# New orders for all engines of an early-fusion transformer block, eight short TensorE fills, six layer norms on ScalarE

## The chip, the cores and the metric

One Trainium2 chip, all eight cores. Each core computes one of the eight samples of the batch; nothing is exchanged between them. The metric is the device time in microseconds of the slowest core. In the profile PE is TensorE, PEld its weight loads, DVE is VectorE, ACT ScalarE, POOL GpSimd and SP SyncE, whose only work here is to issue DMAs.

## The reference

For one sample, with T = 549 rows (37 of the image: one class token and 36 patches; 512 of text) of D = 256 columns, all in float32:

```python
h = concat([tokens(x), txt])                       # 549 x 256
def attn(x):                                       # 16 heads of 16 rows of the reshaped projections
    q, k, v = ((x @ W + b).reshape(16, 16, 549) for W, b in ...)
    a = softmax(einsum('hdt,hds->hts', k, v) * temperature)
    return einsum('hdt,hts->hds', q, a).reshape(549, 256)
h = h + attn(layernorm(h))
def fp4_linear(x, w):                              # both quantised: blocks of 16, scale = max|x|/6, FP4 grid
    return quant(x) @ quant(w).T
def ffn(x):                                        # 256 -> 704 -> 256
    return fp4_linear(silu(fp4_linear(x, w_gate)) * fp4_linear(x, w_up), w_down)
h = h + ffn(layernorm(h))
```

The reshape takes a head not from 16 columns but from about 34 consecutive rows of the projection. So the first heads to be computed need only the last rows.

## The kernel before, in words

The 549 rows are cut into five tiles; `projected[k]` gives them from the last rows (k = 0) to the first (k = 4, with the image's tokens). For each tile k the first part does: text load (`load_text.k`), layer norm (`a_stats`, `a_mean` and `a_norm` on VectorE, `a_rstd` on GpSimd), transposition on TensorE (`turn_x`), its move out of PSUM on ScalarE (`move_normed`), and the products `proj_kv` and `proj_q`. VectorE adds the bias (`bias_kv`, `bias_q`). Then k and v are split into three bfloat16 terms: `scale_k` (times the temperature), `high` and `middle` on ScalarE, `rest` and `low` on VectorE (with `_dve`) or GpSimd. SyncE stores them (`store_parts.k`, `store_q.k`) to scratch in HBM and reads them back by heads (`load_kv.qi`, `load_q.qi`); `load_kv` is twelve DMA issues. It waits for the parts of all tiles that its heads need.

The 16 heads are worked on in five groups `qi` = 0 to 4 of 2, 4, 4, 4 and 2 heads. The softmax stage is cut into 72 units g; group 0 has units 0 to 8, group 1 has 9 to 26, group 2 has 27 to 44, group 3 has 45 to 62, group 4 has 63 to 71. A unit is two products of TensorE in a pair of PSUM banks (line 984), the negated maximum on VectorE (`neg_max`, line 1156) and the exponential with its sum on ScalarE (`probs`, line 805). `invert.qi.c` takes the inverse sums on VectorE, `scale_q.qi.c` multiplies q by them on GpSimd, and `weigh.qi.c.part` on TensorE (line 997) adds up q times the probabilities. A unit of group qi writes over the probabilities of group qi-1, so ScalarE waits there for that group's `weigh`; stacks are double-buffered, so `load_kv.qi` waits for the units of group qi-2. `move_sums.qi` takes the sums out of PSUM, `store_sums.qi` stores them to HBM, one issue for each head, and `load_attn.k` reads the rows of tile k from there. `residual.k` adds them to the rows (GpSimd, or VectorE with `_dve`).

The last part is, for each tile k: norm (`c_stats`, `c_mean`, `c_rstd`, `c_norm`), quantiser (`x_max`, `x_floor`, `x_inverse`, `x_scale`, `x_norm`, `x_mask_grid`, `x_add_up`, `x_take_off`, `x_quant`), `x_turn`, `move_x`, the products `gate.k.f` and `up.k.f` in two halves f, `silu`, `gated`, the same quantiser on the halves (`h_...`), `h_turn`, `move_h`, `down`, `final`, `store_out`. The three weight matrices go through the quantiser as six chunks (`w_....r`, loads `load_raw.0` to `.2` of 704 KB each) beside the softmax stage and are transposed by `turn_w.n`.

All orders come from one list, `SCHEDULE`. Its entries are pairs of a unit number g and words; the words of g come after unit g, those of -1 ahead of unit 0. Every engine walks the whole list, does the steps that are its own and, on TensorE, VectorE and ScalarE, its part of unit g ahead of the words of g. So each engine is a strict queue, SyncE's DMA issues too: a step that waits holds all that stands behind it on that engine. `step>b` gives the PSUM bank. The semaphore waits are in the steps; the list sets the order only.

Ahead of this order TensorE does eight products of the identity with itself (`warm_up(WARM)`), and two more behind `turn_x.0`.

The parts of the order before that matter here, for SyncE, GpSimd and TensorE (from the list, units left out for SyncE and GpSimd):

```text
SP   ... load_kv.0 load_temps.3 load_q.1 store_parts.1 load_feed.1 load_raw.2 load_kv.1 ... load_kv.2 store_q.4 load_feed.0
     store_sums.0 store_parts.4 load_q.3 load_kv.3 load_feed.3 load_attn.0 load_feed.2 store_sums.1 load_attn.1 load_kv.4 ...
POOL ... scale_q.1.4 low.4 w_norm.2 residual.0 scale_q.2.0 scale_q.2.1 w_quant.2 scale_q.2.2 residual.1 c_rstd.0 ...
PE   ... [35] weigh.1.4.0 [36] weigh.1.4.1 [37] [38] [39] turn_w.1 [40] [41] turn_q.3 [42] [43] turn_w.0 [44] weigh.2.0.0 [45] ...
```

## Time and profile before

| | us |
|---|---|
| median of two runs | 177.57 (176.7 and 178.44) |
| the profiled execution | 176.72 |
| its span on the slowest core, 7 | 174.9 |
| spans of the eight cores | 171.5 to 174.9 |
| busy: PE, DVE, ACT, POOL | 144.1, 131.1, 87.2, 73.7 |

The span runs from the first to the last instruction of a core; the time of the execution is 1.8 us longer. Busy time on PE is modelled and overlaps with its weight loads. Times in the rows below are microseconds from the span's start, on core 7. A row of the timeline has start, duration, engine, line, operation, the program's names for output and inputs, and in brackets the idle time ahead of it with what ended it.

### The profile page before, as it was taken

Reading aid. Unit: us, or ns where it says so; the run is one execution under the profiler, and the core shown is the slowest. Engines: PE = TensorE matmul, PEld = TensorE weight load, DVE = VectorE, ACT = ScalarE, POOL = GpSimd, SP = SyncE. Lnnn points to the kernel's source line nnn. Section 1 sums busy time; section 2 is a strip of 40 time slices with the busy share of each in tenths; the row PEclk is TensorE's granted clock in tenths of the full one; section 3 lists DMA queues with packets and bytes.
Section 4 is the critical chain, followed back from the end, with each engine's and each line's share of the span. In section 5 each row is a group of like instructions: output and inputs, shape, how many; then the busy total and the mean of one; then the engine's idle time right before and its main releaser. Section 6 shows DMA issues by size and latency. Waiting matters only on the chain.

```text
span 174.9 us, 2803 instructions; the slowest of 8 cores (171.5 to 174.9 us)
## 1 busy us (share of the span) xinstructions
PE 144.1 (82%) x810; PEld 67.4 (39%) x810; DVE 131.1 (75%) x292; ACT 87.2 (50%) x216; POOL 73.7 (42%) x125
## 2 busy tenths in 40 slices
...
GB/s 71 209 297 118 141 233 79 180 197 146 142 64 81 115 128 16 33 142 122 119 66 61 2 36 46 14 49 2 0 0 15 31 0 0 2 0 32 13 56 34
DMA packets 13746, 13.52 MB, mean 77 GB/s; under 512 B 2609, under 2 KB 12450, under 8 KB 13731
## 3 DMA queue, kind: packets, MB, share of 16 engines
...
## 4 chain that ended last, share of the span: by engine, by line
PE 31%; DVE 22%; issue 16%; DMA 11%; SPq 8%; POOL 8%; ACT 1%; POOLq 1%; DVEq 0%
DVE neg_max L1156 7%; PE ps L918 6%; PE ps L997 6%; PE ps L984 5%; DMA split_scratch<-kv_parts 5%; PE ps L1050 5%; SPq L605 4%; DMA v_stack<-split_scratch 3%; PE ps L1023 3%; PE ps L871 3%; SPq L610 3%; DVE w_steps L1097 2%; PE ps L906 2%; DMA attn_scratch<-sums 2%; POOL w_scaled L446 2%
## 5 line engine op out<-in xcount | busy, mean ns | idle before, releaser
L805 ACT ACTIVATE probs<-ps,neg_max 128x549 f32<-128x549 f32 x72 | 51.3, 717 | 27.8 <-DVE neg_max L1156 21.5
L1156 DVE TENSOR_REDUCE neg_max<-ps 128x1 f32<-128x549 f32 x72 | 50.0, 715 | 9.2 <-PE ps L984 8.7
L984 PE MATMUL ps<-v_stack,k_stack 96*128 96x37 bf16 (+3 forms) x160 | 32.2, 322 | 13.5 <-DMA v_stack<-split_scratch 8.1
L997 PE MATMUL ps<-probs,q_scaled 128*32 128x293 f32 (+3 forms) x320 | 34.4, 433 | 6.7 <-POOL q_scaled L690 5.9
L1023 PE MATMUL ps<-w_gate_up_t,c_quantised_t 128*128 128x320 f32 (+7 forms) x80 | 26.2, 467 | 0.6 <-ACT probs L805 0.4
L984 PEld LDWEIGHTS ps<-v_stack,k_stack 96*128 96x128 bf16 (+1 forms) x160 | 9.8, 105 | 41.5 <-ACT probs L805 21.4
L918 PE MATMUL ps<-wqkv,a_normed_t 128*112 128x512 f32 (+5 forms) x40 | 17.8, 600 | 0.0
L997 PEld LDWEIGHTS ps<-probs,q_scaled 128*32 128x32 f32 (+1 forms) x320 | 8.6, 111 | 21.4 <-issue 10.2
L1023 PEld LDWEIGHTS ps<-w_gate_up_t,c_quantised_t 128*128 128x128 f32 (+3 forms) x80 | 13.1, 175 | 9.2 <-issue 3.0
L1050 PE MATMUL ps<-w_down_t,h_quantised_t 128*128 128x256 f32 (+7 forms) x60 | 15.3, 390 | 0.0
L805 ACT ACTIVATION_READ_ACCUMULATOR probs<-ps,neg_max 128x1 f32 x72 | 14.2, 197 | 0.0
L690 POOL TENSOR_TENSOR q_scaled<-q_t,z_inv 128x64 f32<-128x64 f32 (+1 forms) x20 | 5.4, 270 | 20.3 <-DVE z_inv L1166 14.4
L524 POOL TENSOR_TENSOR qkv<-qkv,temp_rows 112x256 f32<-112x256 f32 (+2 forms) x4 | 2.9, 734 | 21.2 <-DMA temp_rows<-temp_map_dram 16.6
L1066 DVE BATCH_NORM_STATS2 stats<-h_rows 112x6 f32<-112x256 f32 (+4 forms) x10 | 4.1, 420 | 9.9 <-DMA h_rows<-txt_dram 5.5
L1050 PEld LDWEIGHTS ps<-w_down_t,h_quantised_t 128*128 128x128 f32 (+7 forms) x60 | 9.4, 174 | 4.5 <-issue 3.1
L918 PEld LDWEIGHTS ps<-wqkv,a_normed_t 128*112 128x112 f32 (+2 forms) x40 | 8.0, 211 | 7.7 <-issue 7.0
L1144 DVE TENSOR_TENSOR qkv<-ps,bqkv 112x512 f32<-112x512 f32 (+5 forms) x10 | 5.4, 544 | 6.5 <-PE ps L918 6.5
L454 POOL TENSOR_TENSOR h<-kv_rest,h_small 128x320 f32<-128x320 f32 (+6 forms) x8 | 6.2, 781 | 9.3 <-DVE kv_rest L1097 9.3
L516 POOL TENSOR_TENSOR h_rows<-h_rows,attn_rows 64x256 f32<-64x256 f32 (+3 forms) x4 | 3.5, 877 | 14.8 <-DMA attn_rows<-attn_scratch 14.7
L839 ACT ACTIVATE tok_w_t<-ps 128x320 f32<-128x320 f32 (+7 forms) x10 | 4.3, 462 | 10.5 <-PE ps L1023 10.5
L851 ACT ACTIVATE h_quantised_t<-ps 128x384 f32<-128x384 f32 (+7 forms) x10 | 3.9, 399 | 10.8 <-PE ps L1035 10.6
L454 POOL TENSOR_TENSOR w_raw<-w_steps,w_small 128x704 f32<-128x704 f32 x6 | 8.3, 1384 | 2.2 <-DVE w_steps L1097 2.1
...
## 6 DMA issues: line engine op xcount, KB each, us to landing
...
k_stack<-split_scratch SPq DMA_DIRECT2D x18, 68.6 KB, 4.0
v_stack<-split_scratch SPq DMA_DIRECT2D x18, 68.6 KB, 4.2
...
```

Source lines behind the costliest of these rows:

```text
L454: eng.tensor_tensor(blocks(q.values), blocks(q.steps), spread(q.scale, m, n), ALU.mult).then_inc(q.done, 1)
L605: sp.dma_start(stack[n * DH:(n + count) * DH, 0, j, 0:T], part).then_inc(first_in[j], 16)
L610: sp.dma_start(stack[n * DH:(n + 1) * DH, qi % 2, 0:heads[qi], 0:T], split_heads[2 * m + which, r0:r1, :].rearrange("(j d) t -> d j t", j= ...
L690: pool.tensor_tensor(qs[:, s, c, 0:n_heads, 0:DH], qt[:, s, c, 0:n_heads * DH].rearrange("p (j d) -> p j d", d=DH), rz[:, s, QH * c:QH * c ...
L805: act.activation(pt[:, n, :], ps[:, 2 * BANK * slot_of[g]:2 * BANK * slot_of[g] + T], ACT.Exp, bias=negmax[:, qi % 2, n:n + 1], accum_out= ...
L918: mm = pe.matmul(bank(b, m, 0, c1 - c0), a_xt[:, k % 2, a, 0:m], wqkv[:, a, c0:c1], start=(a == 0), stop=(a == DC - 1))
L984: mm = pe.matmul(bank(2 * slot, rows, s0, s1, base), kstack[:, s, j, t0:t0 + rows], vstack[:, s, j, s0:s1], start=True, stop=True)
L997: mm = pe.matmul(ps[32 * j:32 * j + 32, SUMS + s0:SUMS + s1], qs[lo:lo + k, s, c, j, :], pt[lo:lo + k, n, s0:s1], start=(c == 0), stop=(c ...
L1023: mm = pe.matmul(bank(b, m, 0, c1 - c0), c_xt[:, k % 2, a, 0:m], wgu_t[:, a, w * FF + c0:w * FF + c1], start=(a == 0), stop=(a == DC - 1))
L1050: mm = pe.matmul(bank(b, m, 0, D), c_ht[0:rows, k % 2, a, 0:m], wd_t[0:rows, a, :], start=(a == 0), stop=(a == FC - 1))
L1144: dve.tensor_tensor(qkv[0:m, s, c0:c1], bank(b, m, 0, c1 - c0), bqkv[0:m, c0:c1], ALU.add)\
L1156: dve.tensor_reduce(negmax[:, qi % 2, n:n + 1], ps[:, 2 * BANK * slot:2 * BANK * slot + T], AX_X, ALU.max, negate=True).then_inc(max_done, 1)
```

## The change

The whole `SCHEDULE` is written anew: the same steps in another order on every engine, with other PSUM banks. In it:

- SyncE: `store_sums.0 load_feed.0 load_attn.0` come right behind `load_kv.2` and ahead of `load_kv.3`; `load_raw.2` comes behind `load_kv.1`, `load_raw.0` ahead of `load_wq` and `load_tok`; `load_text.0` is the fourth text load and no longer the first.
- TensorE: eight new steps `warm.n`, each of four products of the identity with itself (`WARM_FILL`), seven ahead of unit 0 and one behind unit 3. A fill waits until its bank is free, and nothing waits for it. `weigh` steps stand between the units at more even distances.
- ScalarE: the layer norm of tiles 1 to 4 of the first part (`a_norm_act`) and of tiles 3 and 4 of the last part (`c_norm_act`), as an Identity activation with the scale `rstd` and the bias `shift` = -mean x rstd. GpSimd computes `shift` with one more instruction (`a_rstd_shift`, `c_rstd_shift`). One of the h quantisers takes its steps on ScalarE (`h_grid`).
- Between VectorE and GpSimd: `low.0`, `low.1`, `rest.0` to GpSimd, `rest.1` to VectorE; for the weight chunks 3 and 5 the addition and subtraction in the quantiser to GpSimd (`w_add_steps`, `w_take_steps`), with a `w_mask` and a `w_steps` on VectorE ahead of them; `h_scale` eight times on GpSimd and not four; `residual.1` on VectorE and `residual.2` on GpSimd.

The same stretches of the order after:

```text
SP   ... load_kv.0 store_parts.1 load_q.1 load_feed.1 load_temps.3 load_kv.1 load_raw.2 ... load_kv.2 store_sums.0 load_feed.0 load_attn.0
     load_q.3 store_parts.4 load_feed.2 load_q.4 store_sums.1 load_feed.3 load_kv.3 load_attn.1 load_kv.4 ...
POOL ... scale_q.1.4 residual.0 c_rstd.0 scale_q.2.0 scale_q.2.1 w_add_steps.3 scale_q.2.2 ...
PE   warm.6 warm.9 bias_map.0 turn_x.0 bias_map.1 proj_kv.0 warm.16 warm.20 turn_x.1 warm.7 proj_q.0 turn_x.2 proj_q.1 turn_x.3 warm.3
     proj_kv.1 proj_kv.2 proj_q.2 tok_product turn_q.0 proj_kv.3 proj_q.3 warm.22 [0] [1] [2] [3] warm.19 turn_x.4 [4] ...
     [35] weigh.1.4.1 turn_w.1 turn_q.3 [36] [37] [38] weigh.2.0.0 [39] [40] [41] weigh.2.0.1 [42] [43] [44] weigh.2.1.0 [45] ...
```

```diff
+WARM_FILL = 4
...
-LN_STATS, LN_MEAN, LN_EPS, LN_RSTD, LN_NORMED = range(1, 6)
+LN_STATS, LN_MEAN, LN_EPS, LN_POWER, LN_READY, LN_NORMED = range(1, 7)
...
 SCHEDULE = [
...
-    (21, "load_q.0"),
...
-    (24, "middle.4 scale_q.2.0 scale_q.2.1 weigh.1.1.1 w_quant.2 w_take_off.1 scale_q.2.2"),
...
+    (25, "store_sums.0 rest.4 w_mask_grid.2 load_feed.0 invert.1.3 scale_q.1.2 middle.4"),
+    (28, "load_attn.0 weigh.1.1.1 low.4 load_q.3 weigh.1.2.0 invert.1.4 scale_q.1.3 store_parts.4 w_mask.3"),
...
+            if name == "warm":
+                b = int(bank_no)
+                bank_at[name, args] = (b, None)
+                before[name, args] = [user[b]]
+                user[b] = None
...
-            def inverse_deviation(ln):
+            def inverse_deviation(ln, shifted=False):
...
+                if shifted:
+                    pool.wait_ge(ln.done, LN_POWER)
+                    pool.tensor_scalar(ln.shift, ln.mean_var[:, 0:1], ln.rstd, -1.0, ALU.mult, ALU.mult)\
+                        .then_inc(ln.done, 1)
...
+            def normed_act(ln):
+
+                act.wait_ge(ln.done, LN_READY)
+                act.activation(ln.out, ln.rows, ACT.Identity, bias=ln.shift, scale=ln.rstd).then_inc(ln.done, 1)
...
+            def warm(n):
+                b = bank_free("warm", n)
+                for _ in range(WARM_FILL):
+                    mm = pe.matmul(bank(b, P, 0, P), ident[:, :], ident[:, :], start=True, stop=True)
+                mm.then_inc(warmed, 1)
```

## Rows read from the trace of the kernel before

**Rows 1.** The cores: span and mean granted TensorE clock.

```profile
core 7: 174.9 us, clock 0.902
```

**Rows 2.** Stretches of core 7: busy us (instructions) by engine, clock, DMA.

```profile
core 7: us, PE busy (x) PEld busy (x) DVE busy (x) ACT busy (x) POOL busy (x), PEclk, DMA share, GB/s
31.70:47.50 15.80, 9.51 (x41) 3.27 (x42) 9.18 (x19) 8.16 (x21) 6.71 (x9) 0.61 0.90 166
...
55.10:85.00 29.90, 23.04 (x186) 8.08 (x182) 28.08 (x53) 27.23 (x71) 10.78 (x16) 0.90 0.59 95
85.00:90.20 5.20, 2.81 (x19) 0.63 (x20) 1.30 (x4) 0.00 (x0) 2.81 (x5) 0.50 0.36 85
...
109.50:133.30 23.80, 22.06 (x132) 9.85 (x124) 21.77 (x58) 13.52 (x30) 13.93 (x25) 1.00 0.04 12
133.30:174.90 41.60, 35.41 (x154) 21.94 (x152) 31.61 (x83) 11.46 (x30) 17.71 (x24) 1.00 0.06 19
```

**Rows 3.** The same for line 805 alone, the exponentials, in two cuts.

```profile
55.10:85.00 29.90, 24.19 (x64) 0.90 0.59 95
90.20:109.50 19.30, 13.65 (x36) 0.93 0.18 40
...
52.00:79.20 27.20, 21.49 (x57) 1.00 0.45 85
79.20:92.80 13.60, 5.93 (x16) 0.50 0.67 100
```

**Rows 4.** Timeline around the hole: SyncE's issues, GpSimd, ScalarE.

```profile
63.52 1.97 SPq L629 DMA_DIRECT2D attn_scratch<-sums  x2
...
82.04 0.45 SPq L644 DMA_DIRECT2D attn_rows<-attn_scratch  x1
...
86.37 0.71 POOL L516 TENSOR_TENSOR h_rows<-h_rows,attn_rows 64x256 f32<-64x256 f32 x1 [12.28 <-DMA attn_rows<-attn_scratch]
...
90.30 0.72 ACT L805 ACTIVATE probs<-ps,neg_max 128x549 f32<-128x549 f32 x1 [5.42 <-PE ps L997]
```

**Rows 5.** Timeline at the start: store_parts.1, load_kv.1, its first product.

```profile
30.89 0.56 SPq L580 DMA_DIRECT2D split_scratch<-kv_parts  x1
...
35.47 0.34 SPq L610 DMA_DIRECT2D k_stack<-split_scratch  x1
...
40.52 0.43 SPq L610 DMA_DIRECT2D v_stack<-split_scratch  x1
...
46.13 1.10 PE L984 MATMUL ps<-v_stack,k_stack 96*128 96x512 bf16 x4 [2.94 <-DMA v_stack<-split_scratch]
```

**Rows 6.** The page, part 6: DMA issues, KB each, median us to landing.

```profile
k_stack<-split_scratch SPq DMA_DIRECT2D x18, 68.6 KB, 4.0
```

**Rows 7.** Timeline: TensorE's first products (WARM), and the first norm.

```profile
1.51 3.78 PE L871 MATMUL ps<-ident 128*128 128x128 f32 x16 [1.51 <-POOL ident L663]
...
6.47 0.38 DVE L1074 TENSOR_SCALAR a_normed<-h_rows,mean_var,rstd 112x256 f32<-112x256 f32 x1
```

**Rows 8.** Stretches ahead of, at, and within the half clock from 79.2 on.

```profile
75.00:79.20 4.20, 2.91 (x26) 1.31 (x19) 4.20 (x8) 3.81 (x11) 0.00 (x0) 1.00 0.52 129
52.00:79.20 27.20, 22.59 (x188) 7.90 (x187) 25.95 (x49) 24.30 (x63) 12.23 (x18) 1.00 0.45 85
79.20:92.80 13.60, 8.97 (x52) 2.78 (x49) 7.06 (x16) 6.69 (x18) 4.75 (x10) 0.50 0.67 100
```

**Rows 9.** Groups of instructions by line and form: count, busy us, mean ns.

```profile
L1097 DVE SCALAR_TENSOR_TENSOR w_steps<-w_steps,w_scaled 128x704 f32<-128x704 f32 x6 | 6.2, 1031 | 0.0
...
L530 POOL TENSOR_TENSOR kv_rest<-qkv,kv_parts 112x512 f32<-112x512 f32 x2 | 2.3, 1154 | 0.0
...
L1074 DVE TENSOR_SCALAR a_normed<-h_rows,mean_var,rstd 112x256 f32<-112x256 f32 x3 | 1.2, 396 | 0.0
...
L1074 DVE TENSOR_SCALAR a_normed<-h_rows,mean_var,rstd 117x256 f32<-117x256 f32 x1 | 1.1, 1082 | 0.0
...
L530 DVE TENSOR_TENSOR kv_rest<-qkv,kv_parts 112x512 f32<-112x512 f32 x1 | 0.7, 692 | 0.4 <-ACT kv_parts L752 0.4
...
L805 ACT ACT_TABLE_LOAD x1 | 1.3, 1283 | 0.0
```

More of the change, by code:

```diff
@@ L47 @@
 TERM_RUNS = [(0, 3), (3, 2), (5, 1)]
-LN_STATS, LN_MEAN, LN_EPS, LN_RSTD, LN_NORMED = range(1, 6)
+LN_STATS, LN_MEAN, LN_EPS, LN_POWER, LN_READY, LN_NORMED = range(1, 7)
 KV_TEMPERED, KV_HIGH, KV_REST, KV_MIDDLE, KV_LOW = range(1, 6)
-Q_SCALED, Q_MASKED, Q_STEPS, Q_SUMMED, Q_ROUNDED, Q_DONE = range(1, 7)
+Q_SCALED, Q_MASKED, Q_RAISED, Q_STEPS, Q_SUMMED, Q_ROUNDED, Q_DONE = range(1, 8)
 Tile = namedtuple("Tile", "i rows first")
-Norm = namedtuple("Norm", "rows stats mean_var var_eps rstd out done")
+Norm = namedtuple("Norm", "rows stats mean_var var_eps rstd shift out done")
 Quantiser = namedtuple("Quantiser", "values scaled steps amax inverse scale scale_set scale_at inverted ready_at done")
 SCHEDULE = [
[10 rows of a table removed]
-    (1, "load_maps"),
[92 rows of a table removed]
[101 rows of a table added]
 ]
@@ L320, in fusion_program @@
         rstd = sb("rstd", [P, 2, TILES, 1])
+        shift = sb("shift", [P, 2, TILES, 1])
         a_xn = sb("a_normed", [P, 2, D])
@@ L402, in norm_of @@
             return Norm(rows_of(t), stats[0:m, which, k, :], mv[0:m, which, k, :], veps[0:m, which, k, :],
-                        rstd[0:m, which, k, :], (c_xn if which else a_xn)[0:m, k % 2, :],
+                        rstd[0:m, which, k, :], shift[0:m, which, k, :],
+                        (c_xn if which else a_xn)[0:m, k % 2, :],
                         (c_done if which else a_done)[k])
@@ L470, in mask_to_grid @@
             eng.tensor_scalar(q.steps.bitcast(U32), q.scaled.bitcast(U32), EXPONENT, GRID_BITS, ALU.bitwise_and,
-                              ALU.bitwise_or).then_inc(q.done, 2)
+                              ALU.bitwise_or).then_inc(q.done, 3)
         def whole_steps(eng, q):
             eng.wait_ge(q.done, Q_MASKED)
-            eng.tensor_scalar(q.steps, q.steps, 1.0, GRID, ALU.max, ALU.mult).then_inc(q.done, 1)
+            eng.tensor_scalar(q.steps, q.steps, 1.0, GRID, ALU.max, ALU.mult).then_inc(q.done, 2)
         def add_steps(eng, q):
```

35 lines of the change are left out of this document (29 added, 6 removed), and 199 rows, old and new, of the table SCHEDULE.

## Prediction

> **What bounds the kernel now.** I read the cores first: core 7 sets the span, 174.9 us [rows 1]. Then I cut that span where the exponentials on ScalarE (line 805, one for each of the 72 units) change their pace, and read the busy times of each piece [rows 2] and the exponentials in it [rows 3].
>
> Four regimes come out. Up to unit 9, at 47.5 us, nothing is full: from 31.7 on VectorE is busy 9.2 of 15.8 us, ScalarE 8.2, and TensorE's 9.5 are at 0.61 of its clock. From 55.1 to 85.0 VectorE is busy 28.1 of 29.9 us and ScalarE 27.2 [rows 2]; a unit passes every 0.93 us (64 records of line 805, two to a unit) [rows 3]. From 85.0 to 90.2 ScalarE does nothing at all and VectorE 1.3 us: a hole in the middle of the stage that is otherwise full. After it 18 units take 19.3 us, 1.07 each [rows 3]. From 109.5 on TensorE is nearly full: 22.1 of 23.8, then 35.4 of 41.6 us [rows 2].
>
> The hole has one cause, and the rows lead to it backwards. The exponential of unit 45 starts at 90.30 after 5.42 us without work, for a product of TensorE. TensorE stands before `weigh.2.0.0`, which wants `scale_q.2.0` of GpSimd; and GpSimd's queue has `residual.0` ahead of that, which stood 12.28 us for `attn_rows`. This load was issued only at 82.04, because on SyncE's queue `load_attn.0` stands behind the twelve issues of `load_kv.3`. The sums it wants were sent off by 65.5 [rows 4].
>
> The start is a chain too. Unit 9 is the first of the second group of heads. Its stacks come from `load_kv.1`, issued from 35.47 to 40.52, behind `store_parts.1` at 30.89 and the 4.5 us until that has landed; TensorE does the first product on them at 46.13, 5.6 us after the last issue [rows 5]. The 704 KB of `load_raw.2` are issued just ahead of these pieces and share their way; pieces of this size landed in 4.0 us at the median over the kernel [rows 6].
>
> **The change part by part.** All figures are against the profiled execution, whose span is 174.9 us and whose time was 176.72, so 1.8 us lie around it.
>
> *SyncE's order.* `store_sums.0`, `load_feed.0`, `load_attn.0` now stand before `load_kv.3`, right behind `load_kv.2`. They can be issued by about unit 20 and need some 7 us for store, landing and load; `residual.0` is wanted by unit 28. The 12.28 us wait of GpSimd goes, and with it ScalarE's 5.42 [rows 4]. What is late next is `load_kv.3`: it is now behind `store_sums.1`, which wants `move_sums.1` after unit 34. From there: about 0.9 us to the sums; four store issues and `load_feed.3`, five issues at the 0.46 that the twelve of `load_kv.1` took each (5.05 over eleven steps [rows 5]), 2.3; twelve more, 5.5; landing 4.0 [rows 6]; together 12.7 us after unit 34. Unit 45 is due eleven units later, 11 x 0.93 = 10.2, and two moves on ScalarE of about half a unit each, so 11.3. That leaves 1.4 us of a new wait, with bounds 0 and 3. Term: -5.4 + 1.4 = **-4.0** (-5.4 to -2.4).
>
> `load_raw.2` moves behind `load_kv.1`: its last piece then lands 4.0 us after its issue and not 5.6, -1.6. `store_parts.1` comes directly behind `load_kv.0`; `low.1`, for which it waits, hangs on `load_temps.1`, which is issued about as late as before. At most 1.4 us earlier, and I take 0.4. Term: **-2.0** (-3.5 to +3, the upper end from the fills).
>
> *Eight fills.* Each is four products of 128x128, eight instructions. The first sixteen such instructions took 3.78 us [rows 7], 0.236 each, so a fill costs 1.9 us at that pace and half of it, 0.95, at twice the clock, an estimate. Two stand before `bias_map.0`. There TensorE would wait: the first norm ran from 6.47 to 6.85 with `load_text.0` issued first [rows 7]; three issues of 0.46 now stand ahead of that load, so it is ready after 8.2; the fills end by 9.1 at the latest (5.3 and two times 1.9). Five stand between there and unit 0, three of them ahead of `proj_q.0`. If the clock has come up by then those three cost 2.9 us, while `scale_k`, `high` and `rest` of tile 0 go on elsewhere, and nothing on the chain; if not, 5.7 us, of which some 3 reach `middle.0`, which on ScalarE stands behind `a_norm_act.3` and `move_normed.1`. That is the +3. The eighth, behind unit 3, lies in a wait for a stack. The sum takes zero for all eight.
>
> *Spacing.* The clock fell to half at 79.2 and came back at 92.8; in the 4.2 us before it fell TensorE was busy 2.9 [rows 8], for units 37 to 44 stood in its order without one `weigh` between them. The new order has a `weigh` after every third unit there. What the half clock cost: the 8 units from 79.2 to 92.8 took 13.6 - 5.4 = 8.2 us, 1.02 each, where those at full clock took 0.95 (57 records in 27.2 us) [rows 3], so 0.5; and the 18 units after the hole, some at half clock, lost 18 x (1.07 - 0.95) = 2.1. Term: **-1.3** (-2.1 to 0), the middle of the two.
>
> *Norms on ScalarE.* Four at the start, two near the end. A norm of 112x256 is 0.40 us on VectorE; the one of 117 rows took 1.08, beside a pass of GpSimd [rows 9]. On ScalarE nothing of this form was run: these two are the bounds, and I take 0.4, off the path because ScalarE is under a quarter busy in the start. GpSimd gets one more small instruction for each. Were an identity to need another function table, a reload costs 1.28 [rows 9]; copies ran under either table without one. Term 0, upper bound 2.6. The Trainium skill says more (ScalarE: Activation LUTs, on table sets): relu, copy and identity are in every set, so by it the upper bound goes to zero too; no run yet shows an identity.
>
> *Work moved.* Between units 9 and 63 VectorE has five passes like those of [rows 9] (1.03 us) fewer for the weights, two of them now on GpSimd, the others ahead of unit 0 or behind 63; two masks fewer; but two block maxima and a `w_steps` more. Net about three passes, -3 us. VectorE is full there, but ScalarE stands at 27.2 of 29.9 beside it [rows 2], so half comes through. Term: **-1.5** (-3 to 0). `rest.0` and `low.0` go the other way, 0.69 on VectorE and 1.15 on GpSimd [rows 9]: +0.9 on the chain to `store_parts.0`. Against it `proj_kv.0` comes ahead of `turn_x.1`, perhaps at a better clock. Both together zero, held by the start's bounds.
>
> The stretched norm is where rule and row meet: 0.40 us became 1.08 beside GpSimd [rows 9]. The Trainium skill (SBUF — State Buffer, on engine ports) has an exclusive lock on a pair of ports that VectorE and GpSimd share; the second comer stands until the first is done. The trace agrees as far as one instruction shows.
>
> *The end.* From 109.5 on TensorE has the same products, busy 57.5 of 65.4 us [rows 2], and two weight turns of about 0.65 more. `h_scale` and `h_quant` go to GpSimd more often. I find no hole closed and none opened: term 0 (-2 to +4).
>
> **Sum:** -4.0 - 2.0 - 1.3 - 1.5 = -8.8. The span becomes 166.1, the time 167.9. The two runs shown have a median 0.85 above the profiled one; I add half of that: **168.3 us**, 5.2% under 177.57.
>
> **Rivals.**
> *A, the start gives nothing.* Fills at half the clock put `middle.0` and so the queue behind it 3 us late: +2.0 + 3.0 against the sum, -3.8, so 173.3. For it: the first sixteen instructions ran at 0.236 us [rows 7], and the chain from `proj_kv.0` to `store_parts.0` has no slack. Against: TensorE waits between the last projection and unit 0.
> *B, the hole moves.* `load_kv.3` is late by 6 us and not 1.4, as SyncE stands for `low.4` or `move_sums.1`, and the end is 2 us longer: -8.8 + 4.6 + 2 = -2.2, about 175. For it: seven steps stand in one queue. Against: `low.4` should be there by unit 29.
> *C, slower: the clock stays low in the softmax stage.* At full clock TensorE was busy 22.6 us for 28.5 units, 0.79 each [rows 3, 8]; at half that is 1.59, more than the 0.95 of a unit: +0.64 for each. Half of the 54 units up to 63 would be +17: 185. It cancels the gain from 14 units on. For it: the clock fell although TensorE was at work for 2.9 of 4.2 us. Against: with `weigh` between the units it held from 52.0 to 79.2 [rows 8].
> *D, GpSimd holds VectorE at the end.* After unit 63 GpSimd has about eight instructions more; at 0.68 each (1.08 - 0.40) that is +5.5: 173.8. By the skill's lock this is the expected way; against it, TensorE and not VectorE is the fuller there.
>
> **How the numbers follow.** The forecast, 163 to 171.5: 0.57. A, and D in part, 171.5 to 174: 0.20. B and the rest of D, 174 to 181: 0.13. C: 0.08. Below 163: 0.02. Leaving out 2 in 10 gives 163 to 174.5. A measurement of this kernel tells about 2% from no change. Faster by over 2% (under 174.0): 0.79. Within: 0.12. Slower (over 181.1): 0.09.
>
> **What would show it.** GpSimd's wait at `residual.0` gone, and no idle stretch of ScalarE over 2 us between units 15 and 63: the first term. Unit 9 near 45 us, on `load_kv.1` landed about 4 us after its last issue: the second. A granted clock of 1.0 from about 50 us to the end: the third. Unit 63 near 100 us, then 65 us to the end: the rest. It would be wrong with a wait of TensorE for a stack at unit 45 of over 3 us, unit 0 after 33 us, or more than 69 us from unit 63 on.

## The result and the profile after

| | before | after |
|---|---|---|
| median | 177.1 (10 runs, 176.28 to 179.3) | 184.78 (11 runs, 182.59 to 190.16) |
| the profiled execution | 176.72 | 182.66 |
| its span on the slowest core | 174.9 (core 7) | 180.9 (core 5) |
| median of the eight cores' spans in it | 173.2 | 179.7 |

Slower: the ratio is 1.039, with a 95% interval of 1.0339 to 1.0442. Forecast was 168.3 us, five per cent faster. In some executions, of any kernel, the cores of one die have a lower clock and take longer: the core spans given below leave such executions out, the medians do not, and the stretches of `e2_kv3`, `e5_fill_holes`, `e7_norms_dve` and `e11_all` come from one.

To find where the time went, the starts of some exponentials (unit numbers g) were read from the timeline of all eight cores, and the median of each stretch over the cores taken. The stretches are the same pieces of work in both kernels:

| stretch | before | after | difference |
|---|---|---|---|
| start to unit 9 | 45.8 | 47.0 | +1.2 |
| 9 to 26 | 20.2 | 21.4 | +1.2 |
| 26 to 27 (first unit of group 2) | 0.7 | 3.3 | +2.6 |
| 27 to 35 | 6.5 | 10.5 | +4.0 |
| 35 to 44 | 9.5 | 8.7 | -0.9 |
| 44 to 45 (first unit of group 3) | 6.0 | 5.0 | -1.0 |
| 45 to 63 | 19.3 | 18.5 | -0.8 |
| 63 to 71 | 20.5 | 20.7 | +0.2 |
| 71 to the end | 44.8 | 44.9 | +0.1 |

The rows come to +6.6, against 6.5 in the median span. So nothing is lost or won behind unit 63. The hole at unit 45 is still there, a new one stands at unit 27, and the eight units behind the new one cost more than the hole itself. This is what the windows view of core 5 after shows (as [rows 2]):

```profile
core 5: us, PE busy (x) PEld busy (x) DVE busy (x) ACT busy (x) POOL busy (x), PEclk, DMA share, GB/s
0.00:34.20 34.20, 27.73 (x140) 19.07 (x140) 17.67 (x36) 9.16 (x18) 15.22 (x33) 0.97 0.62 158
...
54.50:69.70 15.20, 11.18 (x90) 3.68 (x86) 12.41 (x25) 13.07 (x34) 10.44 (x13) 1.00 0.59 92
69.70:80.00 10.30, 8.25 (x48) 2.21 (x48) 5.72 (x11) 5.24 (x15) 2.55 (x7) 0.51 0.31 83
80.00:92.40 12.40, 8.74 (x84) 3.16 (x82) 11.12 (x20) 9.70 (x27) 3.97 (x7) 0.99 0.58 85
92.40:96.50 4.10, 1.41 (x8) 0.52 (x12) 0.73 (x3) 0.02 (x1) 1.78 (x2) 0.68 0.86 122
96.50:115.20 18.70, 17.27 (x159) 5.49 (x152) 17.19 (x35) 15.04 (x38) 7.58 (x15) 0.89 0.09 22
```

Read 69.70 to 80.00: VectorE and ScalarE are idle nearly half the time (5.7 and 5.2 of 10.3 us), the clock is at 0.51, and TensorE is busy 8.25 us with only 48 matmul records. In the stretch before, at 1.00, 90 records took 11.18: a record, of mixed shapes, costs 0.17 us at half clock and 0.12 at full. TensorE is the fullest engine in these units. From 92.4 to 96.5 ScalarE does nothing.

Both holes are waits of TensorE for a stack. The groups of instructions, by form, have it in two lines; before, the first of them had 8.1 us behind `v_stack`:

```profile
L1033 PE MATMUL ps<-v_stack,k_stack 96*128 96x512 bf16 x64 | 26.8, 448 | 20.2 <-DMA v_stack<-split_scratch 16.4 <-ACT probs L845 3.5
...
L805 ACT ACTIVATE a_normed<-h_rows,shift,rstd 112x256 f32<-112x256 f32 x2 | 1.1, 586 | 0.0
...
L805 ACT ACTIVATE a_normed<-h_rows,shift,rstd 117x256 f32<-117x256 f32 x1 | 0.6, 602 | 1.4 <-POOL shift L689 1.4
```

And the timeline of core 5 after has the chain to each hole. Its lines answer to [rows 4, 5]:

```profile
5.09 1.98 PE L935 MATMUL ps<-ident 128*128 128x128 f32 x16
...
17.63 0.32 SPq L586 DMA_DIRECT2D split_scratch<-kv_parts  x1
17.99 0.48 SPq L578 DMA_DIRECT2D out_rows<-tok_pos_dram  x1
...
23.36 0.84 SPq L611 DMA_DIRECT2D k_stack<-split_scratch  x1
...
31.79 0.42 SPq L586 DMA_DIRECT2D split_scratch<-kv_parts  x1
...
36.42 0.32 SPq L616 DMA_DIRECT2D k_stack<-split_scratch  x1
...
46.00 1.50 PE L1033 MATMUL ps<-v_stack,k_stack 96*128 96x512 bf16 x6 [2.02 <-DMA v_stack<-split_scratch]
...
50.92 1.16 POOL L542 TENSOR_TENSOR kv_parts<-kv_rest,kv_parts 112x512 bf16<-112x512 f32 x1
52.10 6.01 SPq L586 DMA_DIRECT2D split_scratch<-kv_parts  x2
...
55.35 0.50 POOL L714 TENSOR_TENSOR q_scaled<-q_t,z_inv 37x16 f32<-37x16 f32 x2 [3.28 <-issue]
55.93 0.72 POOL L530 TENSOR_TENSOR qkv<-qkv,temp_rows 117x256 f32<-117x256 f32 x1
...
56.62 1.16 POOL L542 TENSOR_TENSOR kv_parts<-kv_rest,kv_parts 112x512 bf16<-112x512 f32 x1
...
61.30 0.31 SPq L616 DMA_DIRECT2D k_stack<-split_scratch  x1
...
66.61 0.41 SPq L616 DMA_DIRECT2D v_stack<-split_scratch  x1
...
70.91 1.10 PE L1033 MATMUL ps<-v_stack,k_stack 96*128 96x512 bf16 x4 [4.03 <-DMA v_stack<-split_scratch]
...
82.41 0.63 ACT L854 ACTIVATE sums<-ps 128x549 f32<-128x549 f32 x1 [0.57 <-PE ps L1046]
...
83.07 1.68 SPq L635 DMA_DIRECT2D attn_scratch<-sums  x4
...
85.35 0.37 SPq L616 DMA_DIRECT2D k_stack<-split_scratch  x1
...
90.41 0.42 SPq L616 DMA_DIRECT2D v_stack<-split_scratch  x1
...
95.09 1.10 PE L1033 MATMUL ps<-v_stack,k_stack 96*128 96x512 bf16 x4 [4.63 <-DMA v_stack<-split_scratch]
...
96.53 0.72 ACT L845 ACTIVATE probs<-ps,neg_max 128x549 f32<-128x549 f32 x1 [4.11 <-DVE neg_max L1206]
```

*Unit 27.* GpSimd ends `low.2` at 52.08, and `rest.3` and `middle.3` are done by then. `low.3` runs only at 56.62: GpSimd stands 3.28 us before `scale_q.0.4`, which wants the inverse sums of `invert.0.4`, behind units 12 and 13; `scale_k.4` then goes first too. `store_parts.2` and `.3` are one row of 6.01 us on SyncE for that reason. `load_kv.2` needs both, its issues go from 61.30 to 67.0, and the product of unit 27 starts at 70.91.

*Unit 45.* GpSimd no longer stands at `residual.0`, as forecast. But `load_kv.3` is behind `store_sums.1`, its last issue is at 90.41, and TensorE gets the stack at 95.09.

### The profile page after: what moved, and what is told of

Its sections match the earlier page's. It is cut to its first block, busy times and chain, and to the rows that moved or that the text cites. A ratio compares the mean times of both kernels' runs of the same rounds, so it can differ in the third digit from the quotient of the medians.

```text
span 180.9 us, 2942 instructions; the slowest of 8 cores (178.4 to 180.9 us)
## 1 busy us (share of the span) xinstructions
PE 147.7 (82%) x874; PEld 74.0 (41%) x874; DVE 132.0 (73%) x279; ACT 91.1 (50%) x223; POOL 85.6 (47%) x141
## 4 chain that ended last, share of the span: by engine, by line
DVE 24%; PE 24%; SPq 17%; DMA 14%; issue 10%; POOL 7%; ACT 2%; DVEq 0%; POOLq 0%; ACTq 0%
SPq L616 8%; DMA v_stack<-split_scratch 7%; DVE neg_max L1206 7%; PE ps L1046 5%; PE ps L1072 5%; PE ps L1099 5%; PE ps L1033 4%; DMA split_scratch<-kv_parts 4%; SPq L611 4%; PE ps L967 3%; DMA h_rows<-txt_dram 2%; DVE h_scaled L452 1%; DVE h_scaled L1143 1%; POOL kv_parts L542 1%; DVE h_small L1134 1%
## 5 line engine op out<-in xcount | busy, mean ns | idle before, releaser
L1033 PE MATMUL ps<-v_stack,k_stack 96*128 96x37 bf16 (+3 forms) x160 | 31.3, 317 | 20.9 <-DMA v_stack<-split_scratch 16.4
L1072 PE MATMUL ps<-w_gate_up_t,c_quantised_t 128*128 128x320 f32 (+7 forms) x80 | 26.9, 471 | 0.1
L967 PE MATMUL ps<-wqkv,a_normed_t 128*112 128x512 f32 (+5 forms) x40 | 16.4, 554 | 1.7 <-ACT bqkv L776 0.9
L1046 PEld LDWEIGHTS ps<-probs,q_scaled 128*32 128x32 f32 (+1 forms) x320 | 8.8, 114 | 17.6 <-issue 11.6
L1194 DVE TENSOR_TENSOR qkv<-ps,bqkv 112x512 f32<-112x512 f32 (+5 forms) x10 | 5.4, 549 | 10.8 <-PE ps L967 10.8
L967 PEld LDWEIGHTS ps<-wqkv,a_normed_t 128*112 128x112 f32 (+2 forms) x40 | 7.5, 200 | 8.9 <-issue 8.3
L460 POOL TENSOR_TENSOR h<-kv_rest,h_small 128x384 f32<-128x384 f32 (+6 forms) x9 | 7.5, 832 | 7.8 <-DVE kv_rest L1147 7.6
L452 POOL TENSOR_TENSOR w_scaled<-w_raw,w_small 128x704 f32<-128x704 f32 x6 | 8.3, 1384 | 4.4 <-DVE z_inv L1216 3.3
L460 POOL TENSOR_TENSOR w_raw<-w_steps,w_small 128x704 f32<-128x704 f32 x6 | 9.0, 1509 | 0.9 <-DVE w_steps L1147 0.9
L935 PE MATMUL ps<-ident 128*128 128x128 f32 x64 | 9.1, 296 | 0.0
L935 PEld LDWEIGHTS ps<-ident 128*128 128x128 f32 x64 | 8.8, 212 | 0.8 <-issue 0.8
L452 POOL TENSOR_TENSOR h_scaled<-h,h_small 64x320 f32<-64x320 f32 (+7 forms) x8 | 6.9, 862 | 4.2 <-DVE h_small L1139 4.1
## 6 DMA issues: line engine op xcount, KB each, us to landing
attn_scratch<-sums SPq DMA_DIRECT2D x16, 34.3 KB, 1.7
```

Source lines behind the costliest of these rows:

```text
L452: eng.tensor_tensor(blocks(q.scaled), blocks(q.values), spread(q.inverse, m, n), ALU.mult)\
L460: eng.tensor_tensor(blocks(q.values), blocks(q.steps), spread(q.scale, m, n), ALU.mult).then_inc(q.done, 1)
L935: mm = pe.matmul(bank(b, P, 0, P), ident[:, :], ident[:, :], start=True, stop=True)
L967: mm = pe.matmul(bank(b, m, 0, c1 - c0), a_xt[:, k % 2, a, 0:m], wqkv[:, a, c0:c1], start=(a == 0), stop=(a == DC - 1))
L1033: mm = pe.matmul(bank(2 * slot, rows, s0, s1, base), kstack[:, s, j, t0:t0 + rows], vstack[:, s, j, s0:s1], start=True, stop=True)
L1046: mm = pe.matmul(ps[32 * j:32 * j + 32, SUMS + s0:SUMS + s1], qs[lo:lo + k, s, c, j, :], pt[lo:lo + k, n, s0:s1], start=(c == 0), stop=(c ...
```

## The experiments

The runs were made in three batches, each on a chip of its own. Beside the median of all executions the table has the core span: the median span of the eight cores, averaged over executions. The kernel before has 172.8, 172.7 and 172.6 in it on the three chips, and the kernel after 179.7 over eleven executions, made ahead of these batches. So kernels of different batches are compared by core spans. From one execution to the next the core span of one kernel moves by 0.3 to 2 us.

| kernel | median us | core span | 9 to 15 | 26 to 27 | 27 to 35 | 44 to 45 | 45 to 63 |
|---|---|---|---|---|---|---|---|
| before | 177.1 | 172.7 | 8.8 | 0.7 | 6.5 | 6.0 | 19.3 |
| after | 184.8 | 179.7 | 9.2 | 3.3 | 10.5 | 5.0 | 18.5 |
| e1_low3 | 179.7 | 175.2 | 9.3 | 0.7 | 9.0 | 5.0 | 18.9 |
| e2_kv3 | 177.1 | 173.9 | 9.0 | 3.3 | 10.5 | 0.9 | 17.4 |
| e3_both, e3_again | 173.3, 173.0 | 169.5, 169.7 | 9.4, 9.9 | 0.7 | 9.1, 7.6 | 0.9 | 17.4 |
| e4_b_attn0 | 176.9 | 171.6 | 9.0 | 0.7 | 6.5 | 3.2 | 19.7 |
| e5_fill_holes | 180.3 | 175.7 | 8.9 | 3.1 | 7.7 | 5.2 | 17.5 |
| e6_no_fills | 175.3 | 171.3 | 9.9 | 0.7 | 7.6 | 0.9 | 17.4 |
| e7_norms_dve | 174.6 | 169.2 | 9.0 | 0.7 | 8.3 | 0.9 | 17.4 |
| e8_maps | 173.0 | 168.8 | 9.5 | 0.7 | 9.1 | 0.9 | 17.4 |
| e9_maps_fill9 | 175.7 | 169.3 | 7.3 | 1.0 | 8.7 | 0.9 | 17.4 |
| e10_maps_dve0 | 173.0 | 169.7 | 9.3 | 0.7 | 9.1 | 0.9 | 17.4 |
| e11_all | 177.0 | 170.4 | 7.3 | 1.6 | 9.8 | 0.9 | 17.4 |

(The stretches are medians over the cores of the profiled execution, one for each kernel. In the row of `e3_both` and `e3_again` a second figure is that of `e3_again`.)

### The two late stacks

`e1_low3` is the kernel after with GpSimd's `low.3` and its store moved up:

```diff
-    (13, "low.2 store_parts.2 invert.0.4"),
+    (13, "low.2 low.3 store_parts.2 store_parts.3 invert.0.4"),
...
-    (15, "weigh.0.2.0 scale_k.4 low.3 invert.1.0 w_max.4 scale_q.1.0 store_parts.3 high.4"),
+    (15, "weigh.0.2.0 scale_k.4 invert.1.0 w_max.4 scale_q.1.0 high.4"),
```

> The changed kernel with low.3 directly behind low.2 on GpSimd and store_parts.3 directly behind store_parts.2 on SyncE, nothing else. Theory L (late stacks): store_parts.3 goes out near 53.5 us instead of 57.8, load_kv.2 is issued from about 57.5, the wait of TensorE for the stack at unit 27 (4.03 us) falls under 1 us, the clock does not fall there, units 27 to 35 take about 7 us instead of 10.6: 5 to 6 us faster than the changed kernel, about 179. Theory S (the orders as a whole and the work moved to GpSimd and ScalarE cost it): under 1.5 us faster, about 183.5. Theory M (the hole only moves to unit 45): unit 27 on time, but unit 45 then waits 4 us longer, about 184.

`e2_kv3` is the kernel after with `load_kv.3` ahead of `store_sums.1`:

```diff
-    (30, "residual.0 load_q.4"),
+    (30, "residual.0 load_q.4 load_kv.3"),
...
-    (38, "load_feed.3 weigh.2.0.0 load_kv.3"),
+    (38, "load_feed.3 weigh.2.0.0 "),
```

> The changed kernel with load_kv.3 ahead of store_sums.1 and load_feed.3 on SyncE (directly behind load_q.4). Theory L: load_kv.3 goes out from about 75 us instead of 85.35, the 4.1 us in which ScalarE stands before unit 45 are gone, also the half clock behind it: 4 to 5 us faster than the changed kernel, about 180.5. Theory S: the units of the third and fourth group are held by the work of VectorE and GpSimd, so 1 us or less, about 184.

`e3_both` has both edits; `e3_again` is the same kernel, run a second time with the later ones.

> Both edits together: low.3 and store_parts.3 early, load_kv.3 ahead of store_sums.1. Theory L: no wait for a stack from unit 10 on, the clock full from about 55 us to the end, the two gains add up: 9 to 10 us, about 175, near or under the kernel before (177.1). Theory M: the second gain is only there when unit 45 is reached at the old time, together 5 us, about 180. Theory S: 182 or more.

> Both order edits again (low.3 and store_parts.3 early, load_kv.3 ahead of store_sums.1), as the base for its neighbours on this chip: 173 to 174, as measured for it.

Measured, in core spans: -4.5 us for `low.3`, -5.8 for `load_kv.3`, -10.1 for both, so the two add up, as theory L has it. Each edit takes its own hole away and leaves the other. One part of theory L missed: units 27 to 35 take 9.0 us and not 7, for on five of the eight cores of `e1_low3` the clock still fell for a while in them (9.0 to 9.1 us at 0.81, against 7.6 at 1.00 on the other three). What made it fall there without a late stack, no run shows. In `e1_low3` (timeline, core 0) the two stores are out within 1.43 us, the product of unit 27 waits 0.37, and unit 45 still waits:

```profile
51.69 1.43 SPq L586 DMA_DIRECT2D split_scratch<-kv_parts  x2
...
67.06 0.41 PE L1033 MATMUL ps<-v_stack,k_stack 96*128 96x512 bf16 x2 [0.37 <-DMA v_stack<-split_scratch]
...
90.69 1.10 PE L1033 MATMUL ps<-v_stack,k_stack 96*128 96x512 bf16 x4 [4.58 <-DMA v_stack<-split_scratch]
```

In `e3_again` (timeline, core 4) `load_kv.3` goes out from 74.54, `load_attn.0` is still ahead of it, and unit 45 follows unit 44 by 0.9 us:

```profile
74.54 0.32 SPq L616 DMA_DIRECT2D k_stack<-split_scratch  x1
...
80.65 0.43 SPq L616 DMA_DIRECT2D v_stack<-split_scratch  x1
81.12 1.81 SPq L635 DMA_DIRECT2D attn_scratch<-sums  x4
```

By core spans `e3_again` stands at 169.7 against 172.7 for the kernel before on the same chip, 1.7% less. So two positions in the order decide whether the change is 4% slower or somewhat faster.

### Moving `load_attn.0` in the kernel before

Only SyncE's words of the order are shown:

```diff
-  load_q.3 load_kv.3 load_feed.3 load_attn.0
+  load_q.3 load_attn.0 load_kv.3 load_feed.3
```

> The kernel before with load_attn.0 ahead of load_kv.3 on SyncE, nothing else: the one step of the change that was meant for the hole at unit 45. If the hole was due to this order alone: residual.0 no longer waits 12.28 us, ScalarE's 5.42 us are gone, about 171.5. If load_kv.3 sets unit 45 just behind it (it landed about 85.5 and unit 45 began at 90.3): 4 to 5 us faster at most, 172.5. If the hole only moves to a stack, as in the changed kernel: within 1 us of 177.

Core span 171.6 against 172.8 on that chip. The stretch 44 to 45 falls from 6.0 to 3.2. The hole of the old order was real and had in part the cause read from [rows 4], but this alone brought 1.1 us, and with executions of 172.1 and 173.5 before and 171.0 to 172.2 here that is hardly clear of noise. Of the three expectations it is the last: the neighbours of the hole take some back (units 35 to 44 take 9.9 us and not 9.5). In this kernel's timeline, core 1, the piece of it that is left is again a stack, now with `weigh.2.0.0` behind the product:

```profile
84.93 0.64 PE L984 MATMUL ps<-v_stack,k_stack 96*128 96x512 bf16 x2 [1.24 <-DMA v_stack<-split_scratch]
...
86.71 0.72 ACT L805 ACTIVATE probs<-ps,neg_max 128x549 f32<-128x549 f32 x1 [2.54 <-PE ps L997]
```

### The clock behind a hole

`e5_fill_holes` leaves both waits of the kernel after as they are and gives TensorE something to do in them: three fills behind unit 26, four behind `weigh.2.1.0`.

```diff
+    (26, "warm.31>2 warm.32>2 warm.33>2"),
...
-    (44, "weigh.2.1.0 load_kv.4 ...
+    (44, "weigh.2.1.0 warm.34>0 warm.35>0 warm.36>0 warm.37>0 load_kv.4 ...
```

> The changed kernel as it is, stacks late at units 27 and 45, but with three fills on TensorE between units 26 and 27 and four between 44 and 45, inside the two waits. Theory K (part of the loss is the half clock that follows each wait, 4 us at units 27 to 35 alone): the waits stay, the clock stays full behind them, 3 to 6 us faster than the changed kernel, about 180. Theory W (only the waits cost; units 28 to 35 were slow for another reason, as the work on VectorE and GpSimd): within 1 us of the changed kernel, 184 to 185.

Core span 175.7, so -4.0 us, with the waits of the units unchanged (3.1 and 5.2 us). Windows of core 1, first after, then with the holes filled; the second line of each is units 27 to 35:

```profile
67.00:70.40 3.40, 1.47 (x10) 0.53 (x14) 0.79 (x2) 0.84 (x4) 1.40 (x2) 0.53 0.30 41
70.40:82.60 12.20, 11.36 (x73) 3.10 (x66) 8.06 (x16) 6.67 (x18) 2.12 (x5) 0.50 0.23 64
```

```profile
64.00:69.00 5.00, 4.21 (x42) 3.38 (x44) 1.84 (x5) 2.12 (x6) 2.97 (x4) 1.00 0.61 71
69.00:77.00 8.00, 6.67 (x68) 2.21 (x61) 7.72 (x15) 6.92 (x18) 2.12 (x5) 1.00 0.38 96
```

The same work, behind the same wait, takes 12.2 us at 0.50 and 7.7 (inside the 8.0 us window) at 1.00. So the clock of the units behind the hole is a cause of its own, worth 2.8 us in the median core (10.5 to 7.7), and not another face of the late stack. The other 1.1 us come behind unit 45 (45 to 63 takes 17.5 us and not 18.5). `e3_again` shows both cases in one execution. On core 0 the stretch 27 to 35 takes 7.6 us at 1.00, on core 4 9.1 us at 0.81, with no stack late on either. Removing the waits makes the fall of the clock shorter, not impossible.

What remains, 7.7 against 6.5 before, is there at full clock too. Windows of core 7 of the kernel before and of core 0 of `e3_again`, for units 9 to 63, 27 to 35 and 54 to 63:

```profile
47.57:109.63 62.06, 51.29 (x408) 17.35 (x406) 51.90 (x101) 46.55 (x120) 25.03 (x42) 0.86 0.41 74
68.06:74.55 6.49, 5.13 (x48) 1.46 (x44) 6.32 (x13) 5.91 (x19) 5.70 (x6) 1.00 0.11 28
...
99.76:109.63 9.87, 8.45 (x92) 3.42 (x92) 9.47 (x23) 7.74 (x21) 5.54 (x11) 1.00 0.14 37
```

```profile
46.35:103.77 57.42, 48.50 (x398) 17.43 (x399) 50.96 (x98) 46.48 (x121) 29.09 (x44) 0.94 0.43 89
69.17:76.79 7.62, 6.17 (x58) 2.06 (x58) 7.21 (x13) 6.61 (x19) 3.14 (x7) 1.00 0.50 121
...
95.91:103.77 7.86, 7.05 (x74) 2.56 (x73) 7.70 (x17) 6.96 (x19) 2.56 (x6) 1.00 0.12 31
```

With the clock at 1.00 VectorE (the third figure behind the comma) is the fullest engine in all four: 6.32 of 6.49 us and 7.21 of 7.62 in units 27 to 35, 9.47 of 9.87 and 7.70 of 7.86 in units 54 to 63. The new order gives VectorE more to do in the first stretch and less in the second, and the time goes with it. This is read from the rows; no run takes it apart.

### The eight fills

`e6_no_fills` is `e3_both` without the eight `warm.n`:

```diff
-    (-1, "warm.6>6 load_text.2 ... warm.9>1 ... warm.16>3 bias_kv.0 warm.20>3 ... warm.7>7 ... warm.3>5 ... warm.22>7 ...
-    (3, "warm.19>6 load_kv.1 ...
+    (-1, "load_text.2 ...
+    (3, "load_kv.1 ...
```

> Both order edits and none of the eight fills. Theory F (the fills pay: the clock was full from 5.1 to 32.4 us with them and only from 13 to 14 us on before): store_parts.0 and with it units 0 and 9 come 1 to 2 us later, about 175. Theory N (the fills change nothing that lasts, as store_parts.0 went out at 17.6 us in both kernels): within 0.7 us of its neighbour with fills. Theory C (the fills cost, as rival A of the prediction has it): 1 to 3 us faster, about 171.5.

175.27 against 172.97, core span 171.3 against 169.7: the fills bring 1.6 us, as theory F has it. Part of it is in the start. `proj_kv.0` without them (timeline, core 6), and with them (`e3_again`, core 4):

```profile
11.52 3.73 PE L967 MATMUL ps<-wqkv,a_normed_t 128*112 128x512 f32 x4 [0.56 <-ACT bqkv L776]
```

```profile
11.25 1.94 PE L967 MATMUL ps<-wqkv,a_normed_t 128*112 128x512 f32 x4 [0.89 <-ACT bqkv L776]
```

0.93 us for each product against 0.49. The profile grants a clock of 1.00 in both stretches, so that the clock is the reason is argued from the ratio of 1.9 and not shown. The four products take 3.4 to 3.7 us on all eight cores without the fills, and 1.94 on seven of the eight with them. In the median of the cores `store_parts.0` goes out at 19.3 and at 17.6, and unit 0 starts at 34.3 and 33.2, unit 9 at 47.2 and 46.5. So of 1.7 us at the store 0.7 are left at unit 9; where the rest of the 1.6 us comes from is not shown.

### The norms on ScalarE

`e7_norms_dve` is `e3_both` with `a_norm_act.1` to `.4` and `c_norm_act.3`, `.4` as `a_norm` and `c_norm` on VectorE, and `a_rstd`, `c_rstd` without the shift:

```diff
-  a_rstd_shift.1 ... a_norm_act.1 ... c_rstd_shift.3 ... c_norm_act.3 ...
+  a_rstd.1 ... a_norm.1 ... c_rstd.3 ... c_norm.3 ...
```

> Both order edits, and the six norms back on VectorE at the same places of the order, without GpSimd's shift. Theory: an identity took 0.60 us on ScalarE for 256 columns and 0.54 each for two in a row, where VectorE takes 0.40, and the shift adds 0.3 to the chain: 0.5 us each on a chain, so 0 to 1.5 us faster than its neighbour if any of them is on the path. Rival (VectorE has no room at these places): 0.5 to 1.5 us slower.

Core span 169.2 (from two executions) against 169.7: no difference that these runs can tell. Unit 0 starts later, at 34.7 and not 33.2 in the median, but unit 9 at 46.7 and 46.5. A norm of 112 rows takes 0.59 us on ScalarE (the group above) and, back on VectorE, 0.97 at the mean of three here (0.41, 1.33 and 1.18), the two long ones beside a pass of GpSimd:

```profile
L1124 DVE TENSOR_SCALAR a_normed<-h_rows,mean_var,rstd 112x256 f32<-112x256 f32 x3 | 2.9, 974 | 1.0 <-POOL rstd L685 1.0
```

### The start

The kernel after issues nine DMAs between `store_parts.0` (17.63) and the first piece of `load_kv.0` (23.36), the kernel before six (17.56 and 21.87). `e8_maps` is `e3_both` with the three issues of `load_maps` behind `load_tok`, where SyncE has nothing to do.

```diff
-  load_tok a_stats.3 ... w_floor.0 load_maps w_inverse.0
+  load_tok load_maps a_stats.3 ... w_floor.0 w_inverse.0
```

> The two positions mended as before, and the three issues of load_maps moved on SyncE from between store_parts.0 and load_kv.0 to behind load_tok, where the queue is idle. Theory S (the second term of the prediction was lost on SyncE's queue: in the kernel after ten issues stand between store_parts.0 at 17.63 us and the first piece of load_kv.0 at 23.36, before six and 21.87, where it was the landing of the store and not the queue that decided): load_kv.0 starts 4.3 us after store_parts.0, 1.5 us earlier than without the edit, store_parts.1 too, unit 0 and unit 9 both about 1.5 us earlier, median 171.5. Rival L (the pieces of load_kv.0 are bound by the DMA engines' own traffic, whose spacing of issues is 0.7 us against 0.43 elsewhere): unit 0 moves by less than 0.5 us, median 172.7 to 173.3.

(The expectation speaks of ten issues; in the timeline they are nine.) `load_kv.0` starts 4.47 us after the store, not 5.73 (timeline, core 5):

```profile
18.03 0.33 SPq L586 DMA_DIRECT2D split_scratch<-kv_parts  x1
...
22.50 0.84 SPq L611 DMA_DIRECT2D k_stack<-split_scratch  x1
```

Unit 0 goes from 33.2 to 31.7, unit 9 from 46.5 to 45.0, as theory S, the queue's, says. Of these 1.5 us 0.9 are left in the core span (168.8), and the median time is 173.0 where the theory forecast 171.5. In the profiled executions the stretch 27 to 35 took back 1.5 (9.1 against 7.6 in `e3_again`), a stretch that was 9.1 us in `e3_both` too and that goes with the clock, above. Against the kernel before on its chip the ratio is 0.9806, with an interval of 0.9745 to 0.9867: faster, but whether by 2% is open. This is the fastest version by core spans, 2.2% under before.

`e9_maps_fill9` adds three fills, where TensorE waits for the stack of unit 9:

```diff
-    (8, "weigh.0.0.1 load_temps.4 ...
+    (8, "weigh.0.0.1 warm.41>0 warm.42>0 warm.43>0 load_temps.4 ...
```

> e8_maps with three more fills of four products behind weigh.0.0.1, in the wait of TensorE for the first stack of group 1, ahead of unit 9. Theory (the half clock of 46 to 53 us is what that wait leaves behind, and it makes proj_kv.4 and proj_q.4 cost 4 us in one block in which the exponentials run out of products): granted clock near 1.0 through 45 to 53 us, unit 9 unchanged, units 9 to 15 about 1 us quicker (8.7 and not 9.7 us), median 170.5. Rival (the block of the two projections itself holds the units and the fills only sit ahead of unit 9): no change to +1 us.

Both theories are half right. The clock came up: units 9 to 15 take 7.3 us and not 9.5. But the fills themselves ran at the half clock (timeline, core 4; granted 0.50 from 43 to 46 us), so that unit 9 is 0.8 us later in the median, and 2.8 if the slowest core of each execution is taken (48.3 on core 4, 45.4 on core 5 of `e8_maps`):

```profile
42.13 5.09 PE L935 MATMUL ps<-ident 128*128 128x128 f32 x24
...
49.22 2.81 PE L967 MATMUL ps<-wqkv,a_normed_t 128*117 128x512 f32 x8 [1.26 <-ACT probs L845]
```

The two projections take 2.81 us here; in the kernel after, core 5, they took 5.09 (48.33 to 53.42). The core span is 169.3, from two executions at 168.9 and 169.8, against 168.1 to 169.7 for `e8_maps`: no gain, and no loss that these can tell. At unit 15 it is ahead (53.4 and not 54.3 in the median), at unit 35 no longer (75.9 and 75.9).

`e10_maps_dve0` is `e8_maps` with these two steps back on VectorE, and `e11_all` has all of these edits together.

```diff
-  rest.0 ... low.0
+  rest_dve.0 ... low_dve.0
```

> e8_maps with rest.0 and low.0 back on VectorE (in the kernel after they are on GpSimd). Theory (the term +0.9 for the chain to store_parts.0, 0.69 against 1.15 for each of two passes): store_parts.0 is issued 0.9 us earlier than in e8_maps, and unit 0 and all that follow move with it: median 170.6. Rival (ScalarE's norms and moves ahead of middle.0 set it, or the queue of issues again): store_parts.0 moves by less than 0.3 us, time as e8_maps.

> All of it: the two positions, load_maps early, three fills ahead of unit 9, rest.0 and low.0 on VectorE. If the three small terms add up: 173.1 - 1.5 - 1.0 - 0.9 = 169.7. If they hide one another, as e8_maps.

`store_parts.0` comes no earlier. Where `proj_kv.0` took 1.94 us, on seven cores of `e8_maps` and five of this one, it is issued at 17.4 us on average in both; on the other cores, where `proj_kv.0` took 3.4 to 3.5 us, at 19.6 to 19.8. Unit 9 is at 45.3 against 45.0, core span 169.7 against 168.8. The rival holds: nothing comes through. As this kernel has the edit of `e8_maps` too and stands where `e3_again` does, the 0.9 us of `e8_maps` are at the edge of what these runs can tell. The core span of `e11_all`, 170.4, rests on one execution; it shows no sum of gains, and no more can be said.

## Why the prediction was wrong

It forecast -8.8 us on the profiled span; the median core took 6.5 us more.

*SyncE's order: -4.0 forecast; this is the step that failed, in two places.* The first half held: GpSimd's wait at `residual.0` is gone. The step "what is late next is `load_kv.3`" named the right successor and sized it at 1.4 us. The parts of that sum were good. From the end of unit 34's exponential (81.75) it wanted 0.9 us for the sums, 2.3 for five issues, 5.5 for twelve and 4.0 for the landing; measured were 1.3, 2.3, 5.5 (85.35 to 90.83) and 4.3, so 13.3 and not 12.7. Two things were missing. Unit 45 was due not 11.3 us later but 10.6 (unit 44 at 91.61 and 0.72 for it). And landing was set against the start of an exponential, while a product and a maximum come between the two: 95.09 to 96.53, 1.4 us that otherwise run ahead. 2.8 + 1.4 = 4.2 us of wait, with a forecast bound of 3. The hole had moved from one wait to another of nearly the same size, and `e2_kv3` shows it worth 5.8 us with what follows.

The other place is `load_kv.2`, a wait that the sum does not have at all. The prediction looked at what `load_kv.3` was moved behind and at no other stack. GpSimd's `low.3`, now behind `scale_q.0.4` and `scale_k.4`, does not appear in it. The order alone would have shown it: `scale_q.0.4` wants the sums of units 12 and 13, `store_parts.3` wants `low.3`, `load_kv.2` wants `store_parts.3`. In time: both stores out by 58.11 (52.10 + 6.01) where `e1_low3` has 53.12 (51.69 + 1.43), and unit 27 2.6 us late. `e1_low3` puts 4.5 us on it, clock included.

*Spacing: -1.3 forecast.* Where both stacks are on time the clock holds better, and 45 to 63 takes 17.4 us in the median against 19.3 before, -1.9. But by the rows that gain is not the clock's. Units 45 to 54 take 9.5 us on core 7 before, at 0.87, and 9.6 on core 0 of `e3_again`, at 1.00: what the clock gives back there, more work of VectorE takes (busy 7.96 and 9.28 us). Units 54 to 63 stand at 1.00 in both and take 9.9 and 7.9: the whole gain, where VectorE has less to do, as the windows above show. The prediction put 2.1 us of the 18 units behind the hole on the half clock, although by its own [rows 8] the clock was back at 92.8, 2.5 us behind the start of unit 45. No run takes the spacing by itself. Rival C's mechanism, given 8% and a price of 0.64 us a unit, struck just behind the new hole: 10 us at 0.50, of which `e5_fill_holes` shows 2.8 us to be the clock's. That is 0.35 us a unit in the median and (12.2 - 7.7) / 8 = 0.56 on core 1, so the price was near on the worst core and nearly twice too high in the median; the condition was wrong. The rival asked whether the clock would stay low throughout the stage; the thing to ask was what a new wait does to it.

*Work moved: -1.5 forecast, from 3 us less on VectorE between 9 and 63.* Measured there is 0.9 us less: 51.90 before, 50.96 in `e3_again`. Passes did go, the two kinds of 1.03 and 0.89 us ([rows 9] has the first) from eight to three. But other instructions of VectorE now run beside GpSimd's longer passes and are stretched, as this norm, which took 0.41 us before (`e3_again`, core 0):

```profile
93.70 1.39 POOL L460 TENSOR_TENSOR w_raw<-w_steps,w_small 128x704 f32<-128x704 f32 x1
93.86 1.38 DVE L1124 TENSOR_SCALAR c_normed<-h_rows,mean_var,rstd 128x256 f32<-128x256 f32 x1
```

The prediction had the row for it, 0.40 us become 1.08 [rows 9], and used it for rival D alone. By stretches at full clock the new order loses 1.3 us in units 15 to 26 (12.05 against 10.8 on the four cores before that are at 1.00) and 1.1 in 27 to 35, and wins 2.0 in 54 to 63; 35 to 44 takes 8.7 and not 9.5, with the clock before between 0.59 and 0.75. Together that is -0.5 us. No run takes this term by itself.

*The start: -2.0 forecast, +1.2 measured at unit 9, +3.6 at unit 0 (30.5 and 34.1 in the median), past the 33 us that the prediction had named.* One part held. With `load_raw.2` behind `load_kv.1`, the stack of unit 9 is there 4.1 us after the last issue ended (41.88 to 46.00) and not 5.2 (40.95 to 46.13), 1.1 us of the 1.6 forecast. The step that failed is that `load_kv.0` was taken to stay where it was: "issued about as late as before" is said of `load_temps.1`, but `store_parts.1` and all behind it stood in SyncE's queue for `load_kv.0`. Averaged over the eight cores its first piece is issued at 23.9 us and not 20.7, and unit 0 starts at 33.9 and not 30.4. Half of that delay is the queue between `store_parts.0` and `load_kv.0`, 5.7 us and not 4.0, with three issues of `load_maps` in it. `e8_maps` shows this half: that move undone gives unit 9 back 1.5 us. The other half lies ahead of it: `store_parts.0` itself goes out at 18.1 and not 16.6, and `proj_kv.0` starts at 10.8 and not 9.2. `e10_maps_dve0` shows that `rest.0` and `low.0` are not its cause; no run shows what is.

*Fills: 0 forecast, worth a gain of 1.6 us.* The bound of +3 was on the wrong side. The fills ahead of `proj_kv.0` were over before its input was there (it waits for ScalarE's bias, 0.89 us), and with them it ran nearly twice as fast.

*Norms: 0 forecast, held* within the noise of `e7_norms_dve`. An identity on ScalarE took 0.60 us, above the 0.4 taken and below the bound of 1.08, and no table was loaded for it. The Trainium skill (ScalarE: Activation LUTs, on table sets) has identity in every set; the trace agrees, with the same four loads of 1.28 us as before.

*The end: 0 forecast, held*: 44.8 and 44.9 us from unit 71 on. Rival D, GpSimd holding VectorE there, did not show. *Rival A* (173.3, the start gives nothing) was right in its place and wrong in its cause: not slow fills but SyncE's issues and a later `store_parts.0`. *Rival B* (the hole moves, about 175) was the nearest in kind, but it laid the lateness to `low.4` and `move_sums.1`, knew of one stack, and added nothing for the clock.

So the failure was not in the costs of single steps: five issues took 2.3 us, twelve 5.5, the landing 4.3 for 4.0, a fill 0.99 for 0.95 to 1.9. It lay in following one stack through a new order and not all five.
